# Attention and ternary FFN layer: the row maxima of batch 0 between GpSimd's ternary pieces, and another order of buffers for the raw second weights

## The diff under test

In unit (0, 2) GpSimd makes three pieces of the first weights instead of four ahead of the maxima of (0, 3), half 0. The fourth piece and the first two of the second weights follow at the end of that unit; the last two of the second weights move into unit (0, 3), behind its add_products. The raw pieces of the second weights lie in xn, xb, y, y2 instead of y, y2, xn, xb, so the first of them frees xn. In unit (0, 3) SyncE moves the maxima of half 1 first, and then waits for five pieces instead of eight ahead of the load of xn.

```diff
--- before.py
+++ after.py
@@ -262,7 +262,7 @@
         first_parts = [parts, w1_sb[:, :, :].rearrange("p i (e a t) -> p i e a t", e=2, a=PARTS),
                        w2_sb[:, :, :].rearrange("p (i n) d -> p i (n d)", i=2).rearrange("p i (e a t) -> p i e a t", e=2, a=PARTS), parts]
         raw_again = [h1b[:, :, :].rearrange("p t f -> p (t f)"), h1_f[:, :], *(part[:, :, :].rearrange("p n t -> p (n t)") for part in hid),
-                     *(part[:, :, :].rearrange("p t f -> p (t f)") for part in (y, y2, xn, xb))]
+                     *(part[:, :, :].rearrange("p t f -> p (t f)") for part in (xn, xb, y, y2))]
         scratch = qa[2][:, :, :].rearrange("p h t -> p (h t)")
 
         names = """weights_loaded weights_high weights_low xt_high xt_low rope_loaded bias_scaled bias_spread bias_ready bias_folded consts_loaded w1_loaded w2_loaded w1_again w2_again abs_summed sums_ready thresholds_set thr_half signs_done ternary_done
@@ -486,10 +486,12 @@
                 if tail if g else tail_before:
                     tail_out(b - 1 + (g - 1) // G, (g - 1) % G)
                 if (b, g) == (0, G - 1):
-                    sp.wait_ge(s["ternary_done"], 2 * TERNARY_PIECES)
+                    move_maxima(b, g, 1)
+                    sp.wait_ge(s["ternary_done"], TERNARY_PIECES + 1)
                 if prepared(b, g)[0] >= 0:
                     tail_in(*prepared(b, g))
-                move_maxima(b, g, 1)
+                if (b, g) != (0, G - 1):
+                    move_maxima(b, g, 1)
                 if len(proj) > 1:
                     proj_out(*proj[0])
                 for at in projected_next(b, g):
@@ -1510,8 +1512,11 @@
                 for at in proj[:1]:
                     add_products(pool, nc.gpsimd, *at)
                 if (b, g) == (0, 2):
-                    for piece in range(TERNARY_PIECES):
+                    for piece in range(TERNARY_PIECES - 1):
                         ternary(0, piece)
+                elif (b, g) == (0, G - 1):
+                    for piece in range(2, TERNARY_PIECES):
+                        ternary(1, piece)
                 for at in proj[1:]:
                     split_x(*at)
                     split(pool, nc.gpsimd, *proj[0])
@@ -1534,8 +1539,9 @@
                 for at in projected_next(b, g):
                     split_x(*at)
                 if (b, g) == (0, 2):
-                    for piece in range(TERNARY_PIECES):
-                        ternary(1, piece)
+                    ternary(0, TERNARY_PIECES - 1)
+                    ternary(1, 0)
+                    ternary(1, 1)
                 if prepared(b, g)[0] >= 0:
                     normalise(*prepared(b, g))
```

## The computation

```python
# x: (16, 1024, 256), 16 heads of 16, FFN 256 -> 1024 -> 256
q, k, v = proj(Wq, bq), proj(Wk, bk), proj(Wv, bv)      # rope on q and k, q * 16 ** -0.5
attn = softmax(einsum('bhsd,bhtd->bhst', q, k))
x = layernorm(x + einsum('bsd,ed->bse', attn @ v, Wo) + bo)
def _quantize(W):                                        # ternary weights: -1, 0, 1
    gamma = mean(abs(W))
    return clip(round(W / (gamma + 1e-5)), -1.0, 1.0)
h = relu(einsum('bsd,fd->bsf', x, _quantize(W1)) + b1)
x = layernorm(x + einsum('bsf,df->bsd', h, _quantize(W2)) + b2)
```

## Where the time went without the edit

| | |
|---|---|
| median of 3 runs | 3300.99 us (3298.05 to 3305.05) |
| the profiled execution | 3303.37 us, span 3301.6 us, mean granted TensorE clock 0.988 |
| busy share of the span | PE 98%, DVE 91%, ACT 77%, POOL 65% |
| TensorE busy, 350 to 1350 us | 999.77 of 1000 us, granted clock 1.00 |
| TensorE busy, 208 to 256 us | 44.07 of 48 us, granted clock 0.89 |
| granted clock, 222 to 230 us | 0.50 in each 2 us (1.00 from 208 to 220, 0.89 from 220 to 222, 0.55 from 230 to 232, 1.00 behind) |

### Profiler output for the unedited kernel

One profiled execution on the slowest core, in us unless ns is written; L12 is line 12 of the kernel. 1 busy time (PEld: TensorE's weight loads), 2 busy tenths in 40 slices (PEclk: granted clock), 3 DMA queues, 4 the chain that ended last, 5 costly groups with the idle time before them and its releaser, 6 DMA issues. The chain is left out here.

```text
span 3301.6 us, 82481 instructions
## 1 busy us (share of the span) xinstructions
PE 3248.1 (98%) x31190; PEld 1786.8 (54%) x31190; DVE 2990.3 (91%) x5721; ACT 2532.8 (77%) x4971; POOL 2149.4 (65%) x2440
## 2 busy tenths in 40 slices
PE   6999999999999999999999999999999999999997
PEld 4444555555555555555555555555555555555546
DVE  7889999999999999999999999999999999999965
ACT  3777777777777777777777777777777777777773
POOL 2575766766766766766766766766766766754444
PEclk7999999999999999999999999999999999999999
DMA  8444354454354354354454354354354354354211
GB/s 215 108 99 105 92 116 103 98 116 109 91 116 108 93 116 107 93 116 104 97 116 109 92 116 107 93 116 108 92 116 105 95 116 107 93 110 86 57 42 54
DMA packets 312557, 341.27 MB, mean 103 GB/s; under 512 B 77280, under 2 KB 260448, under 8 KB 312160
## 3 DMA queue, kind: packets, MB, share of 16 engines
q1 hardware_dynamic: 311584, 335.20, 44.4%
q10 hardware_dynamic: 576, 0.79, 0.2%
HBM read 195.37 MB, written 140.51 MB: 102 GB/s over the span
## 5 line engine op out<-in xcount | busy, mean ns | idle before, releaser
L1074 DVE TENSOR_REDUCE mxp<-ms 128x1 f32<-128x512 f32 x4064 | 2617.6, 683 | 232.2 <-PE ms L749 186.5
L900 ACT ACTIVATE prob<-sc 128x512 f32<-128x512 f32 x4096 | 2225.5, 597 | 634.3 <-PE sc L760 607.3
L760 PE MATMUL sc<-qa,ka 50*128 50x512 f32 x4096 | 1543.3, 445 | 4.3 <-DMA qa<-maxima 3.4
L749 PE MATMUL ms<-ka,qa 48*128 48x512 f32 x4064 | 1537.3, 446 | 2.9 <-DVE mxp L1292 2.2
L760 PEld LDWEIGHTS sc<-qa,ka 50*128 50x128 f32 x4096 | 688.9, 185 | 1067.9 <-ACT prob L900 918.8
L777 PE MATMUL ob<-prob,v_sb 128*17 128x512 f32 (+1 forms) x8656 | 1094.2, 577 | 2.7 <-ACT at_st L907 2.4
L749 PEld LDWEIGHTS ms<-ka,qa 48*128 48x128 f32 x4064 | 684.1, 185 | 10.0 <-DVE mxp L1074 3.9
L1405 POOL TENSOR_TENSOR ve<-mv,eps_sb 128x2 f32<-128x2 f32 x119 | 23.4, 197 | 492.8 <-DVE mv L1101 492.8
L1426 POOL TENSOR_TENSOR hid_r<-hid,hid_r 128x512 fp32r<-128x512 f32 x240 | 308.7, 1286 | 19.2
L777 PEld LDWEIGHTS ob<-prob,v_sb 128*17 128x17 f32 x8656 | 143.7, 95 | 273.5 <-issue 273.2
L597 PEld LDWEIGHTS job<-h_t,w_sb 64*128 64x128 f32 x3840 | 261.0, 186 | 23.7 <-issue 0.6
(11 more groups left out here) (157 smaller groups left out, 2843.3 us busy)
## 6 DMA issues: line engine op xcount, KB each, us to landing
qk_parts<-parts SPq DMA_DIRECT2D x122, 512.0 KB, 4.3
ka<-qk_parts SPq DMA_DIRECT2D x378, 128.0 KB, 4.7
qa<-qk_parts SPq DMA_DIRECT2D x378, 128.0 KB, 7.4
attention<-at_st SPq DMA_DIRECT2D x128, 256.0 KB, 3.0
v_ones<-v_st SPq DMA_DIRECT2D x64, 272.0 KB, 2.4
v_sb<-v_ones SPq DMA_DIRECT2D x64, 272.0 KB, 8.4
xn<-x SPq DMA_DIRECT2D x64, 256.0 KB, 4.8
ao<-attention SPq DMA_DIRECT2D x128, 128.0 KB
```

Source lines behind the costliest of these rows:

```text
L749: nc.tensor.matmul(ms[upto(b, g, NS1, at) % MS_BANKS][:, :], operand(qa, b, g, j, ROWS)[:, qt * P:(qt + 1) * P], operand(ka, b, g, j, ROWS ...
L760: nc.tensor.matmul(sc[upto(b, g, HG * STEPS, n) % SC_BANKS][:, :], operand(ka, b, g, j, ROWS + MROWS)[:, tt * P:(tt + 1) * P], operand(qa, ...
L900: nc.scalar.activation(prob[st_ % 2][:, j, :], sc[upto(b, g, HG * STEPS, n) % SC_BANKS][:, :], ACT.Exp).then_inc(s["exp_done"], 1)
L1074: nc.vector.reduce_max(mxp[(b * G + g) % 2][:, kh, j * TT + qt:j * TT + qt + 1], ms[upto(b, g, NS1, at) % MS_BANKS][:, :], AX.X).then_inc( ...
```

## Forecast, written ahead of the run

TensorE was taken to bound the kernel, busy nearly without a break after batch 0. The sum was 3301.0 - 5.3 = 3295.7 us; the forecast was 3295.6 us, between 3290.5 and 3300.5.

## Measured

About level: a run takes 0.23% less time than it did.

| | before | after |
|---|---|---|
| median | 3303.84 us (3298.05 to 3309.49, 20 runs) | 3296.53 us (3291.7 to 3299.8, 20 runs) |
| ratio | | 0.9977, 95% interval 0.997 to 0.9984 |
| span of the profiled execution | 3301.6 us | 3294.6 us |

The kernel is faster by 7.3 us between the medians; the interval of the ratio stands for 5.3 to 9.9 us. The traces, one execution of each kernel, tell where most of it comes from.

The account below looks back on a forecast made before the run.

Parts of the forecast that it names:

- the loss stays lost: TensorE is busy nearly without a break after batch 0, so time lost in batch 0 stays lost until the end.
- the load comes in time: Unit (0, 3): with 4.45 us taken from ahead of the negation, the load lands near 216.4, ahead of 218.1 us.
- the mis-sized term: Stall and slow clock before unit (0, 3): interval of 29.48 us against 24.16 the unit before, 5.3 us to be won.
- the slow clock: Behind TensorE's 2.67 us idle time the clock is 0.50 for some 8 us; it stays up once the stall goes.
- SyncE's shorter wait: SyncE's wait in unit (0, 3): worth nothing of itself, since nothing behind it was late.
- they find room: Two pieces, 8.9 us, fit GpSimd's 10.87 us idle before the negation at 262.02; the other three cannot delay (0, 3)'s turn.
- its rival: Two pieces delay the negation at 262.02; TensorE waits at batch 1's start, clock falls, near 3308 us; slower had 0.04.

## Review

### Why the prediction came out right, and where it was short

**The cause.** The work goes by units, a batch and a quarter of the heads, each in two halves. The kernel got faster because the row maxima of the first half of unit (0, 3), the last quarter of batch 0, were negated by GpSimd 1.66 us after VectorE had turned them (its transpose) instead of 6.24 us, 4.58 us sooner, so that TensorE no longer waited for them. That wait cost 6.02 us by the interval between two turns of VectorE: 2.67 us of idle time, and 3.35 us more with a granted clock of 0.50, 1.2 GHz, for some 10 us behind it (221.6 to 231.8 us; the prediction read some 8). GpSimd makes the FFN weights ternary (-1, 0 or 1) in eight pieces. With the fourth of them alone put back ahead of the maxima, TensorE idled for 2.58 us, the interval was 29.35 us instead of 23.46, and the time was that of the kernel before (ratio 1.0002, interval 0.9993 to 1.0011).

**That the loss stays lost.** The prediction held that TensorE is busy nearly without a break behind batch 0, so that the gain would reach the end. It did: VectorE's turn of the maxima near 255 us comes 6.64 us earlier than before, and the last one, near 3190 us, 6.72 us; 0.64 us of each were there at the turn near 186 us, ahead of the pieces that moved.

**That the load comes in time.** The prediction expected the maxima at TensorE near 216.4 us, against 218.1 us, where TensorE had run out of work before. In the trace after, the first score that needs them starts at 217.44 us, 0.99 us behind the score ahead of it, with no wait.

**The size, the mis-sized term.** The prediction took 24.16 us, the interval of the unit before, for what the interval should last, and so put the loss at 5.3 us. The interval measured without the stall is 23.46 us, and the loss 6.0. The two intervals don't hold the same work: in the trace after, TensorE has 48 matmul records of projections (queries, keys and values) between the turns of 161.31 and 185.50 us and 36 between those of 208.57 and 232.03. The 12 more are one projection of values, at 163.03 us, which takes 0.87 us. An interval with the same jobs would have been the right measure.

**The number, with luck in it.** The forecast of 3295.6 us (its sum gives 3295.7) and the measured 3296.53 lie 0.9 us apart because two errors nearly cancel. The three runs known at the time had a median of 3300.99 us, and 20 runs have 3303.84, 2.9 us more; the gain between the medians was 7.3 us and not 5.3, 2.0 us more. In another set of runs the kernel before had 3299.83 us, so that medians of one kernel differ by 4 us between sets. The ratio of 0.9977 also lies beyond the 0.2% within which the forecast saw the time with a chance of 0.66; the outcome had 0.30.

**What the clock added.** The prediction took the slow clock for a consequence of the stall. All five traces with a stall for the maxima show it, and in the kernel after, without one, the clock stays at 1.00 there:

| kernel (times in us) | TensorE idle | interval between turns | without stall | lost | lost beyond the idle time |
|---|---|---|---|---|---|
| kernel after, with two comparisons more ahead of the maxima | 1.18 | 28.13 | 23.46 | 4.67 | 3.49 |
| kernel after, one piece put back | 2.58 | 29.35 | 23.46 | 5.89 | 3.31 |
| before | 2.67 | 29.48 | 23.46 | 6.02 | 3.35 |
| kernel before, one piece moved alone (stall at the next half) | 4.95 | 29.98 | 23.07 | 6.91 | 1.96 |
| kernel after, SyncE and buffers as before (stall at the next half) | 15.06 | 39.83 | 23.07 | 16.76 | 1.70 |

The three short stalls cost their idle time and some 3.4 us. Behind the two long ones the addition is smaller: there the clock falls while TensorE still stands idle, and part of the slow time is over when it starts again. In the stall of 4.95 us the clock is at 0.50 from 244.4 us on, TensorE starts at 247.39, and the clock is back at 251.2: some 4 us of slow work instead of 10. In the stall of 15.06 us the granted clock is 0.50 with nothing running, and some 4 us of slow work follow as well. The long stalls stand at the other half of the unit, so that their length is not the only difference. The Trainium skill, "TensorE: Matmul & The Clock Gate", section "What's actually happening", says that the slow clock is the resting state and that activity releases it; the trace agrees, with 0.50 while nothing ran in the stall of 15.06 us and 1.00 again after TensorE had worked on.

**SyncE's shorter wait, undervalued.** The prediction called it worth nothing of itself, as nothing behind it had been late. That was so for the kernel before, but two of the eight ternary pieces now end only near 252 us. With the old wait for all eight pieces ahead of the second half's maxima, and the old buffers, TensorE stood for 15.06 us and lost 16.8. The new order, wait and buffers together earn nothing that the runs show; they keep the move from costing more than it wins. No run takes them apart.

**Where the other pieces went.** The prediction trusted that they find room, and named as its rival that the two pieces moved into unit (0, 3) delay the first maxima of batch 1. They did not: the pieces fit into 10.87 us of GpSimd's idle time and left 1.79, and the maxima near 255 us were negated 0.28 us after their turn. That these two moved as well was needed: with the fourth piece of the first weights moved behind the maxima alone, and all four of the second weights left behind it, GpSimd negated the maxima of the second half at 242.12 us, 10 us behind their turn, and a stall of 4.95 us took back 6.9 us.

**What stays open.** The medians differ by 7.3 us, the interval between the turns by 6.0; the measured 5.3 to 9.9 us hold both, and no row shows a further gain that belongs to the change. Why the clock falls behind one gap of about 1.3 us and not behind another is open as well.

### What to carry to other kernels

Work that an engine off the critical path does in program order ahead of a small step can be the whole delay of the busiest engine: follow the chain back from the wait, and put the long work behind the short step. Then look at every later step that the moved work now stands ahead of, and at every wait that counts that work; moving one piece alone only moved the stall. Price a stall of TensorE by comparing a whole interval with an undisturbed one of the same jobs, since the slow clock behind a short gap can cost more than the gap: 3.49 us behind 1.18 us here.

### What the hardware showed beyond that

A gap of 1.3 us in TensorE, the wait for ScalarE's copy of the outputs near 175 us, stands in all six traces. In five the granted clock stays at 1.00 and the matmul group behind it takes 0.62 to 0.63 us; in one, the kernel with two comparisons more, the clock falls to 0.50, the group takes 1.05 us and the interval is 2.7 us longer. The program up to there is the same in all of them but for the order of buffers.

The end of the kernel differs from execution to execution too. From the last turn of the maxima to the end the six traces take 102.1 to 108.8 us. In three of them (the kernels before and after, and the one with SyncE and buffers as before, 106.3 to 108.8 us) the granted clock falls to 0.50 some 6 us behind that turn and stays there for some 10 us; in the other three (102.1 to 104.8 us) it stays at 1.00 for the 24 us behind the turn. TensorE's longest idle time just ahead was 0.2 us in all six, so a slow stretch can come without a stall to speak of. With two comparisons more, the last turn came 7.8 us later than in the kernel after, and the span was only 3.6 us longer.

So single executions differ by a few microseconds with the same work, and a difference of this size is better read from the stretch that a change touches than from spans.
